# Sorting the edges inside the stage of the attention's inputs, in pieces on DVE, instead of in a stage of its own ahead of it

### What is the reference?

```python
def reference(x, src, dst, ...):          # x (10000, 1024), src and dst (12500,), dst ascending in the data
    ms = jnp.mean(jnp.square(x), axis=-1, keepdims=True)
    y = x * jax.lax.rsqrt(ms + EPS) * rms_w
    y = y @ W_down                         # (1024, 256)
    xl = (y @ Wl).reshape(n, H, D)         # 4 heads of 64
    xr = (y @ Wr).reshape(n, H, D)
    msg = xl[src] + xr[dst]
    act = jnp.where(msg > 0, msg, 0.2 * msg)
    e = jnp.einsum('ehd,hd->eh', act, att)
    m = jax.ops.segment_max(e, dst, num_segments=n)
    p = jnp.exp(e - m[dst])
    ...                                    # sums over the edges of each node, W_up, layernorm,
    ...                                    # then the second network with three layers of segment_sum(h[src], dst)
```

### What was edited?

`place_edges` is gone as a stage. Its loads, constants on POOL and operations on DVE move into `attention_inputs`; the moves stay in SBUF and are no longer stored and loaded. The zeros that the scan adds shrink from 79 tiles to 20, and the operations themselves stay as they were (`make_moves` has those of `place_edges` after the reduction), but the large ones on DVE are cut into pieces of at most 20 tiles (40 for the marking, 25 columns of edges for the last reduction). `sort_edges` puts the pieces between the operations of the first six steps. The helper `run` gets `first`, the number of steps written out ahead of the loop: six on DVE, four on PE. The two matmuls of the counts run on PE inside its step 2 and write a PSUM bank of the outputs `xlr_ps`; the left-right products of tile 3 wait until DVE has copied them. POOL's scatter waits for `placed`, which DVE signals in step 5, and SP reads back the table of pairs at its end.

```diff
+FEW = 20
...
-def run(eng, total, unroll, skew, step, last=0):
-
-
-    for i in range(unroll):
-        step(i, i, 0)
-    with eng.Fori(1, (total - last) // unroll) as q:
+def run(eng, total, unroll, skew, step, last=0, first=0):
+
+
+    first = first or unroll
+    for i in range(first):
+        step(i, i % unroll, i // unroll)
+    with eng.Fori(first // unroll, (total - last) // unroll) as q:
         for u in range(unroll):
             step(eng.snap(q * unroll + u), u, q)
...
-        zeros = sb("zeros", [EP, NARROW_TILES, EC], BF16)
+        zeros = sb("zeros", [EP, FEW, EC], BF16)
...
         SPLITS = 4 + KD
+        TAKEN = 2
...
         def _(sp):
+            sp.dma_start(src_i[:], src.rearrange("(p c) -> p c", p=EP)).then_inc(edges_in, 16)
+            sp.dma_start(dst_i[:], dst.rearrange("(p c) -> p c", p=EP)).then_inc(edges_in, 16)
             sp.dma_start(wd_whole[:], W_down.rearrange("(k p) n -> p k n", p=P)).then_inc(weights_in, 16)
             with nc.allow_non_contiguous_dma("a column of weights"):
                 sp.dma_start(rw[:], rms_w.rearrange("(k p) -> p k", p=P)).then_inc(weights_in, 16)
...
                     sp.dma_start(wlr_whole[:, :, 0:HID], Wl.rearrange("(k p) n -> p k n", p=P)).then_inc(weights_in, 16)
                     sp.dma_start(wlr_whole[:, :, HID:2 * HID], Wr.rearrange("(k p) n -> p k n", p=P)).then_inc(weights_in, 16)
                     sp.dma_start(att_b[:], att.rearrange("h d -> (h d)").partition_broadcast(P)).then_inc(weights_in, 16)
-                    sp.dma_start(moves[:], moves_dram).then_inc(weights_in, 16)
+                    sp.wait_ge(made, 8)
+                    sp.dma_start(packed_dram.rearrange("(p k) c -> p k c", p=P), no_edge[:]).then_inc(blank_out, 16)
+                    sp.dma_start(pointers_dram.rearrange("(p k) c -> p (k c)", p=P), no_node[:].bitcast(I32)).then_inc(blank_out, 16)
 
             run(sp, T, 2, 0, step, last=2)
+            sp.wait_ge(placed, 1)
+            for w in range(2):
+                sp.dma_start(item_tiles_dram[w].rearrange("(p c) -> p c", p=P), item_tile_i[:, w, :]).then_inc(out_done, 16)
+            sp.wait_ge(out_done, 32)
+            with nc.allow_non_contiguous_dma("items and tiles of four pairs side by side"):
+                sp.dma_start(env.pairs[:], item_tiles_dram[:, 0:PAIRS].rearrange("w (q u) -> q w u", u=QUAD)).then_inc(out_done, 16)
+            sp.wait_ge(out_done, 48)
...
                 if j == 0:
                     pe.wait_ge(y_lo.sem, y_lo.after(p))
                 pe.wait_ge(xlr_out.sem, xlr_out.room(t))
+                if isinstance(p, int) and t == 2 * TAKEN - 1:
+                    pe.wait_ge(taken, 1)
                 mm = products(xlr_ps[j][:], lambda a, k: yT[a][:, u, k, j * P:(j + 1) * P], lambda b, k: wlr[b][:, k, :], KH)
                 mm.then_inc(xlr_done.sem, 1)
 
+            def sum_counts():
+                pe.wait_ge(counted, 1)
+                pe.wait_ge(xlr_out.sem, xlr_out.room(2 * TAKEN - 1))
+                nc.tensor.matmul(xlr_ps[1][:, 0:TILES], before[:], count[:], start=True, stop=True)
+                nc.tensor.matmul(xlr_ps[1][:, P:P + TILES], ones[:], count[:], start=True, stop=True).then_inc(summed, 1)
+
+            pe.wait_ge(made, 14)
             turn(0, 0, 0, 0)
             turn(0, 0, 0, 1)
             pe.wait_ge(split, SPLITS)
...
                 for j in range(2):
                     if nxt:
                         turn(p + 1, 1 - u, q + u, j)
+                    if j == 1 and isinstance(p, int) and p == TAKEN:
+                        sum_counts()
                     if inside(p, T):
                         down(p, u, j)
                 for j in range(2):
                     if inside(p - 1, T):
                         left_right(p - 1, 1 - u, j)
 
-            run(pe, T, 2, 1, step, last=2)
+            run(pe, T, 2, 1, step, last=2, first=4)
...
-                wait_apart(act, (weights_in, 96), *readers)
+                wait_apart(act, (weights_in, 80), *readers)
...
+            act.wait_ge(made, 14)
...
+            sort = Chain(stage, dve, "sort_chain", 96)
+            link = sort.link
+
+            def over(lo, hi):
+                return [EP, hi - lo, EC]
+
+            def tiles_of_edges():
+                dve.wait_ge(edges_in, 32)
+                dve.wait_ge(made, 14)
+                link(v.tensor_copy(dst_f[:], dst_i[:]))
+                link(v.tensor_scalar(tile_f[:], dst_f[:], -(P - 1) / 2.0, 1.0 / P, ALU.add, ALU.mult))
+                link(v.tensor_scalar(tile_f[:], tile_f[:], MAGIC, MAGIC, ALU.add, ALU.subtract))
+
+            def mark(lo, hi):
+                link(v.tensor_tensor(onehot[:, lo:hi], tile_f[:].unsqueeze(1).broadcast_to(over(lo, hi)),
+                                     tile_no[:, lo:hi].unsqueeze(2).broadcast_to(over(lo, hi)), ALU.is_equal))
+
+            def count_up(lo, hi):
+                link(v.tensor_tensor_scan(rank[:, lo:hi].rearrange("p t c -> p (t c)"), onehot[:, lo:hi].rearrange("p t c -> p (t c)"),
+                                          zeros[:, 0:hi - lo].rearrange("p t c -> p (t c)"), 0.0, ALU.add, ALU.add))
+
+            def counts():
+                link(v.memset(last[:], 0.0))
+                for lo in range(0, NARROW_TILES, FEW):
+                    hi = min(lo + FEW, NARROW_TILES)
+                    link(v.tensor_copy(last[:, lo + 1:hi], rank[:, lo:hi - 1, EC - 1]))
+                link(v.memset(count[:, NARROW_TILES:TILES], 0.0))
+                link(v.tensor_tensor(count[:, 0:NARROW_TILES], rank[:, :, EC - 1], last[:, 0:NARROW_TILES], ALU.subtract))
+                v.tensor_copy(ones_t[:, 0:1], ones_t[:, 0:1]).then_inc(counted, 1)
+
+            def shifts():
+                dve.wait_ge(summed, 1)
+                link(v.tensor_copy(base[:], xlr_ps[1][:, 0:TILES]))
+                link(v.tensor_copy(total[:], xlr_ps[1][:, P:P + TILES]))
+                v.tensor_copy(ones_t[:, 0:1], ones_t[:, 0:1]).then_inc(taken, 1)
+                dve.wait_ge(taken, 1)
+                link(v.tensor_tensor_scan(ends[:], ones_t[:], total[:], 0.0, ALU.mult, ALU.add))
+                link(v.tensor_tensor(shift[:], ends[:], total[:], ALU.subtract))
+                link(v.tensor_scalar(ends[:], shift[:], -(P - 1) / 2.0, 1.0 / P, ALU.add, ALU.mult))
+                link(v.tensor_scalar(ends[:], ends[:], MAGIC, MAGIC, ALU.add, ALU.subtract))
+                link(v.tensor_tensor(ends[0:EP, :], ends[0:EP, :], tile_no[:], ALU.add))
+                link(v.tensor_copy(env.upto[0:1, 0:NARROW_TILES - 1], ends[0:1, 1:NARROW_TILES]))
+                link(v.scalar_tensor_tensor(shift[:], shift[:], -1.0, base[:], ALU.add, ALU.add))
+                link(v.tensor_tensor(shift[0:EP, :], shift[0:EP, :], last[:], ALU.subtract))
+
+            def move_up(lo, hi):
+                link(v.tensor_tensor(rank[:, lo:hi], rank[:, lo:hi], shift[0:EP, lo:hi].unsqueeze(2).broadcast_to(over(lo, hi)), ALU.add))
+
+            def keep(lo, hi):
+                link(v.tensor_tensor(rank[:, lo:hi], rank[:, lo:hi], onehot[:, lo:hi], ALU.mult))
+
+            def places(lo, hi):
+                link(v.tensor_reduce(packed[:, lo:hi], rank[:, :, lo:hi].rearrange("p t c -> p c t"), AX.X, ALU.add))
+
+            def make_moves():
+                link(v.tensor_scalar(item_f[:], packed[:], -(P - 1) / 2.0, 1.0 / P, ALU.add, ALU.mult))
...
+                v.tensor_copy(item_tile_i[:], item_tile[:]).then_inc(placed, 1)
+
+            def sort_edges(p, part):
+
+                if p == 0 and part == 0:
+                    mark(NARROW_TILES // 2, NARROW_TILES)
+                if p == 0 and part == 1:
+                    count_up(0, FEW)
+                if p == 0 and part == 2:
+                    count_up(FEW, 2 * FEW)
+                if p == 1 and part == 0:
+                    count_up(2 * FEW, 3 * FEW)
+                if p == 1 and part == 1:
+                    count_up(3 * FEW, NARROW_TILES)
+                    counts()
+                if p == TAKEN and part == 1:
+                    shifts()
+                if p == 2 and part == 2:
+                    move_up(0, FEW)
+                    keep(0, FEW)
+                if p == 3 and part == 0:
+                    move_up(FEW, 2 * FEW)
+                    keep(FEW, 2 * FEW)
+                if p == 3 and part == 1:
+                    move_up(2 * FEW, 3 * FEW)
+                    keep(2 * FEW, 3 * FEW)
+                if p == 3 and part == 2:
+                    move_up(3 * FEW, NARROW_TILES)
+                    keep(3 * FEW, NARROW_TILES)
+                if p == 4:
+                    places(part * (EC // 4), (part + 1) * (EC // 4))
+                if p == 5 and part == 0:
+                    places(3 * (EC // 4), EC)
+                if p == 5 and part == 1:
+                    make_moves()
+
+            tiles_of_edges()
+            mark(0, NARROW_TILES // 2)
             rest_x(0, 0, 0)
             rest_x(0, 0, 1)
```

(147 more changed lines are left out.)

### What does the profiler show before the change?

One profiled execution on the slowest core, in us unless ns is written; L12 is line 12 of the kernel. 1 busy time (PEld: TensorE's weight loads), 2 busy tenths in 40 slices (PEclk: granted clock), 3 DMA queues, 4 the chain that ended last, 5 costly groups with the idle time before them and its releaser, 6 DMA issues. The chain is left out here.

```text
span 3477.5 us, 58471 instructions
## 1 busy us (share of the span) xinstructions
PE 2898.7 (83%) x17260; PEld 2421.3 (70%) x17260; DVE 2129.3 (61%) x3875; ACT 1752.8 (50%) x3559; POOL 1463.5 (42%) x1535
## 2 busy tenths in 40 slices
PE   0799992346677999999999879967977986999998
PEld 0799991224456999999999756645755665888886
DVE  7466666888654666656665325723752575777777
ACT  0565650013153444444444446745754664777777
POOL 1677507773281222222222373374357232333333
PEclk9999995568698999999999999999999997999999
DMA  0555534441663333333333233442443343444443
GB/s 6 163 154 157 154 122 136 126 128 50 219 183 117 121 120 118 121 121 118 119 116 113 87 105 100 140 116 86 134 135 103 104 140 125 148 151 151 149 149 139
DMA packets 246428, 438.67 MB, mean 126 GB/s; under 512 B 36748, under 2 KB 165558, under 8 KB 246278
## 3 DMA queue, kind: packets, MB, share of 16 engines
q1 hardware_dynamic: 154518, 284.34, 25.6%
q10 hardware_dynamic: 61840, 87.75, 6.9%
q0 software_dynamic: 29920, 64.64, 6.9%
HBM read 279.34 MB, written 157.06 MB: 125 GB/s over the span
## 5 line engine op out<-in xcount | busy, mean ns | idle before, releaser
L1297 POOL TENSOR_TENSOR mid_x_buf<-mid_x_buf,mid_bd_b 128x256 f32<-128x256 f32 x320 | 237.6, 778 | 665.8 <-ACT mid_xn L1414 665.8
L2036 POOL TENSOR_TENSOR post_x1o<-post_x1b,post_bb_b 128x1024 f32<-128x1024 f32 x80 | 192.3, 2404 | 379.3 <-DMA post_x1b<-x1b_rows 379.3
L1639 PE MATMUL sum_bank<-sum_h_src,sum_sel_l 128*128 x1056 | 266.1, 397 | 94.3 <-SPq L1608 61.7
L1619 POOL DMA_INDIRECT sum_h_src<-h_rows,packed x294 | 283.0, 963 | 89.5 <-issue 84.1
L1856 POOL TENSOR_TENSOR layer_z<-layer_z,weights_nb_b 128x256 f32<-128x256 f32 x240 | 171.8, 748 | 339.5 <-DVE layer_z L1900 339.5
L1639 PEld LDWEIGHTS sum_bank<-sum_h_src,sum_sel_l 128*128 128x128 f32 x1056 | 193.0, 193 | 168.7 <-issue 146.6
L1668 DVE TENSOR_TENSOR sum_sel_l<-iota_row,pointers 128x512 f32<-128x512 f32 x132 | 90.9, 692 | 287.6 <-PE sum_bank L1639 276.5
L1529 DVE TENSOR_TENSOR mid_hidT_lo<-mid_hid,mid_hidT_hi 128x256 fp32r<-128x256 f32 x160 | 93.7, 585 | 241.3 <-ACT mid_hidT_hi L1429 241.3
L1766 PE MATMUL layer_a_ps<-layer_zT,weights_wa 128*128 128x512 f32 x480 | 217.4, 596 | 1.3 <-DVE layer_aT_lo L1870 1.3
L577 DVE TENSOR_TENSOR pre_xT_lo<-pre_xT_ps,pre_xT_hi 128x1024 fp32r<-128x1024 f32 x80 | 98.0, 1225 | 163.5 <-ACT pre_xT_hi L512 163.5
L1255 PE MATMUL mid_w_ps<-mid_xnT_hi,inputs_w_hi 128*128 128x256 f32 x1280 | 181.8, 284 | 1.3 <-DVE mid_xnT_lo L1493 1.0
(11 more groups left out here) (279 smaller groups left out, 8000.9 us busy)
## 6 DMA issues: line engine op xcount, KB each, us to landing
x1b_rows<-mid_x_buf ACTq DMA_DIRECT2D x80, 512.0 KB, 3.4
post_x1b<-x1b_rows SPq DMA_DIRECT2D x80, 512.0 KB, 3.4
pre_x_buf<-in_x_dram SPq DMA_DIRECT2D x79, 512.0 KB, 3.8
mid_x_buf<-in_x_dram SPq DMA_DIRECT2D x79, 512.0 KB, 4.4
out_dram<-post_x1o SPq DMA_DIRECT2D x78, 512.0 KB, 2.6
layer_h_row<-h_rows SPq DMA_DIRECT2D x60, 512.0 KB, 4.4
h_rows<-rows SPq DMA_DIRECT2D x60, 512.0 KB
scores_prow<-pair_pointers SPq DMA_DIRECT2D x44, 256.0 KB, 3.3
```

Of the source, the lines that this page charges most:

```text
L1297: ins = nc.gpsimd.tensor_tensor(x_buf[:, s, n:n + HID], x_buf[:, s, n:n + HID], bd2_b[:, n:n + HID], ALU.add)
L1619: pool.indirect_dma_start(out=h_src[:, i, :], out_offset=None, in_=h_dram, in_offset=bass.IndirectOffsetOnAxis(ap=env.packed[:, i, 0:1], a ...
L1639: nc.tensor.matmul(bank[:, bass.ds(tile & (BANKS - 1), 1), 0:HID], sel[:, k // QUAD % R, u, :], h_src[:, bass.ds(item, 1), :], start=False ...
L2036: nc.gpsimd.tensor_tensor(x1o[:, r, :], x1b[:, u % RB, :], bb_b[:], ALU.add).then_inc(x1o_done.sem, 1)
```

### What were the times without the change?

| what | value |
|---|---|
| time, median of 3 (lowest, highest) | 3482.88 us (3482.82, 3483.78) |
| the profiled execution: time, span | 3479.24 us, 3477.5 us |
| mean granted clock of PE, as a share of full speed | 0.935 |
| PE, DVE, ACT, POOL busy over the span | 83%, 61%, 50%, 42% |
| first DMA issue (edges, on SP); the issue of the second edge load | 0.82 us; 1.26 us |
| POOL's memset of the 7,900 zeros | 1.84 to 8.52 us |
| DVE's first and last operation of the sort | 9.89 us, 75.53 to 75.70 us |
| PE, DVE busy from 0 to 80 us | 1.12 us, 63.2 us |
| granted clock, 0 to 500 us; 520 to 540 us; 900 to 1000 us | 1.00; 0.57; 0.79 |

### Faster or slower?

Run time went down by 1.5%.

| | before | changed |
|---|---|---|
| median of 4 runs (lowest to highest) | 3483.3 us (3482.82 to 3483.78) | 3431.29 us (3427.94 to 3436.88) |
| changed over before | | 0.9852, 95% interval 0.9835 to 0.9869 |
| the profiled execution: time, span | 3479.24 us, 3477.5 us | 3431.28 us, 3429.6 us |
| mean granted clock of PE | 0.935 | 0.935 |
| PE, DVE, ACT, POOL busy | 83%, 61%, 50%, 42% | 85%, 62%, 51%, 43% |

The kernel became faster by 52.0 us, 1.5%. Busy time hardly changed (PE 2898.7 and 2900.4 us, DVE 2129.3 and 2130.0 us): the same work was overlapped.

What follows compares the result with a forecast made beforehand. The prediction took PE to bound the stage at about 10.1 us a step, with DVE limiting the first six steps once it did the sort. Starting 85.4 us earlier less 32 us lost gave -53, so 3430 us, range 3415 to 3447.

Steps and rivals of the forecast that it cites:

- The start: Attention's inputs: loads issued at about 1.6 us, PE's first full step near 23.5 us instead of 108.93, 85.4 us earlier.
- the half of the marking: Start of the fused stage: the first half of the marking, 8.4 / 2 us, fits under the wait for the nodes.
- The load of the six steps: DVE, first six steps: sort near 60 us, own work 34, waiting some 3, together 97 us where PE needs 61.
- What the steps give back: First six steps: 97 us on DVE against PE's 61, about 4 us of lead regained at the end, 32 us lost.
- the dearer case: First six steps: PE, with gaps, at half rate (20.2 us a step) costs about 25 us more, giving 3455 us.
- The scatter: POOL: starts near 121 us instead of 100.79, takes the same 307, ends near 428, hidden before the stage's end near 464.
- The way to a slower kernel: Late scatter takes 2.04 us for 1.54 per instruction, ends near 530 us with the stage: about 3495 us; slower 0.02.
- The size: Whole kernel: -85.4 + 32 = -53 us, so 3430 us; faster 0.96, within 0.2% 0.02, slower 0.02.

### Why was the prediction right?

**Main cause.** The 52.0 us come from work that used to run alone and now runs beside other work. The projections of the nodes start 84.8 us earlier (PE's first full step at 24.15 us for 108.93), and 31.2 us of that are lost again in the first six steps, where DVE does the sort on top of its own work and PE waits for it. The next stage starts 53.6 us earlier. With the sort in the fused stage but in one stretch ahead of the steps the kernel took 3458.46 us against 3484.91, so about half of the gain (26.5 us) is that of the fused stage with nothing hidden. Its parts can be read from that run's trace: DVE starts the sort at 4.98 us for 9.89, since GpSimd writes 2,000 zeros a partition in 1.76 us instead of 7,900 in 6.68 (4.9 us; a separate stage with short zeros, which no run has, might have this part too); the 11.3 us between DVE's last operation of the sort (75.70) and the weight load (87.04), with the stores, the read back of the pairs and the barrier, are gone; from the end of the sort at 72.30 us to PE's first full step at 82.44 are 10.1 us for the 21.9 from the weight load, as the loads, transposes and high parts are done by then (11.8 us); and the sort itself took 67.3 us for 65.8 (-1.5 us), as the scan was cut in four and a few small copies were added. The other 25 us are the hiding of the sort under PE's steps.

**The start.** It was forecast that the first full step would move from 108.93 to about 23.5 us. It moved to 24.15. This held because the distance from the weight load to the first full step was taken as it stood in the trace before (21.9 us; after 22.6), with the half of the marking under it, which fell into DVE's wait for the first tiles: DVE still waited 4.25 us behind it.

**The load of the six steps.** Forecast: 60 us of sort, 34 us of DVE's own work and 3 us of waiting, 97 in all. Measured, from 24.01 us to the end of step 5 on DVE at 121.95: 97.9 us. The sum was right within 1 us by luck: its two parts were off in opposite directions. The sort took about 63 us. Cut into pieces, the same operations took longer in sum; this is the summary of the tile of ranks (op, times, ns smallest/median/largest, starts):

```profile
L531 DVE TENSOR_TENSOR_SCAN pre_rank<-pre_onehot,pre_zeros x4: 4107/4315/4316, 33.9 to 49.9; 125x2000 f32<-125x2000 f32 x3, 125x1900 f32<-125x1900 f32 x1
...
L559 DVE TENSOR_TENSOR pre_rank<-pre_rank,pre_shift x4: 2127/2231/2231, 65.5 to 85.5; 125x2000 f32<-125x2000 f32 x3, 125x1900 f32<-125x1900 f32 x1
L562 DVE TENSOR_TENSOR pre_rank<-pre_rank,pre_onehot x4: 2137/2242/2245, 67.8 to 87.7; 125x2000 f32<-125x2000 f32 x3, 125x1900 f32<-125x1900 f32 x1
L565 DVE TENSOR_REDUCE pre_packed<-pre_rank x4: 3662/3709/3794, 91.0 to 108.7; 125x25 f32<-125x1975 f32 x4
```

The scan took 17.1 us for 16.6 in one piece, moving up and keeping 17.7 for 16.8, and the reduction, in quarters of the columns, 14.9 for 14.0. With all of the sort ahead of the steps the scan, cut in four, took 17.2 us with PE idle beside it, so its extra comes from the cuts. DVE's own work with its gaps was near 32 us and not 34. That the scan costs twice what the other passes do (2.1 ns for each of its elements, 1.06 for the marking) is in the trace on both sides; the Trainium skill, "DVE: opcode table, instruction layouts, handler registers and perf-mode slots", section 6, says that the built-in scan runs at half throughput, and the trace agrees.

**What the steps give back.** Forecast 32 us, measured 31.2. That DVE's time alone set it was an argument then. With the four reductions to places done twice, 14.6 us more on DVE, the kernel took 3445.64 us: this moved the start of the next stage by 15.6 us and the median by 14.4. In the changed kernel DVE shows no wait over 0.2 us between 27.3 and 128.5 us. At the end of step 5 DVE was 36.1 us behind where the shift alone would have put it (121.95 us against 170.65 before, less 84.8), and 4.9 us of that were no loss, as DVE's slack behind PE took them up afterwards; the forecast had 4 us for this.

**Half rate on PE.** The prediction gave a kernel of 3455 us in case PE, with gaps, ran these steps at half rate. PE did fall to half rate, for a short while after each long gap. This is PE's timeline around two gaps, and below it windows around the first (columns: length, busy us of PE, PEld, DVE, ACT and POOL with their instructions, granted clock, DMA share, GB/s):

```profile
78.82 2.07 PE L306 MATMUL pre_y_ps<-pre_xT_hi,pre_wd_hi 128*128 128x256 f32 x8 [4.98 <-DVE pre_xT_lo L491]
80.69 1.58 PE L306 MATMUL pre_y_ps<-pre_xT_lo,pre_wd_hi 128*128 128x256 f32 x8
82.11 1.12 PE L306 MATMUL pre_y_ps<-pre_xT_hi,pre_wd_lo 128*128 128x256 f32 x8
...
91.13 1.09 PE L367 MATMUL pre_xT_ps<-ident,pre_x_buf 128*128 128x128 f32 x8 [1.42 <-DVE pre_xT_lo L491]
97.68 2.08 PE L306 MATMUL pre_y_ps<-pre_xT_hi,pre_wd_hi 128*128 128x256 f32 x8 [5.46 <-DVE pre_xT_lo L491]
```
```profile
68.00:73.80 5.80, 5.80 (x39) 5.06 (x37) 5.73 (x4) 2.77 (x6) 0.00 (x0) 1.00 0.58 188
73.80:79.00 5.20, 0.22 (x2) 0.18 (x2) 5.06 (x7) 3.31 (x5) 0.00 (x0) 0.93 0.27 92
79.00:81.00 2.00, 2.00 (x10) 2.00 (x11) 1.97 (x2) 0.59 (x2) 0.00 (x0) 0.50 0.70 182
82.00:88.00 6.00, 6.00 (x49) 5.78 (x48) 5.83 (x9) 1.80 (x3) 0.00 (x0) 1.00 0.29 87
```

After a gap of 5.0 us eight matmuls of 256 columns take 2.07 us instead of the usual 1.19, with the granted clock at 0.50, which is 1.2 of 2.4 GHz; the third group of eight, at 82.11 us, takes its usual 1.12, with the clock at 1.00. After the gap of 1.42 us at 91.13 nothing falls: eight transposes take 1.09 us where the usual is 1.03. The Trainium skill, "TensorE: Matmul & The Clock Gate", Part 1, says that the gate knows only these two levels and that the lower one follows idleness; the windows of the changed kernel agree. Up to the last gap the half rate cost nothing, since DVE, which was behind, never waited for PE. Only after the last gap, at 115.43 us, is PE the one that is waited for: its 24 matmuls there take 4.7 us instead of the usual 2.95, so at most 1.7 of the 31.2 us are the clock's. So what was wrong about the dearer case is its size: after each of the four long gaps in the steps PE lost 1.3 to 2.0 us, and not the 10 us of a step at half rate.

**The scatter.** Forecast from 121 to about 428 us, hidden. Measured 120.61 to 427.5, with 42 us left before DVE ended the stage. Two of its terms were misread. The scatter before took 309.4 us (100.79 to 410.2) and not the 307 of the forecast; the changed kernel's took 306.9, so that its end came out right was luck. The 2.5 us lie at its start: before, its third to fifth indirect DMA took 1.76, 2.04 and 1.55 us, and none of the first ten in the changed kernel took over 1.5. And the prediction put the end of the stage near 464 us; it came at 469.8. The stage before ended at 523.1, with DVE's last scores (PE's last products end at 519.1), which less 53 is 470. Neither error touched the difference. The way to a slower kernel that the prediction named, a scatter that ends after the stage, is real, but its cause is the start and not the rate: with the sort spread over eighteen steps most indirect DMAs still took 1.18 us, with 0.30 between two, the scatter began at 215.45 us and ended at 520.8, and the kernel took 3485.80 us, the whole gain lost, although PE ran almost without a gap.

**The size.** Forecast -53 us, measured -52.0; the profiled executions differ by 47.9 us, 5.7 less than at the start of the next stage. 2.2 of those 5.7 us go in the stage that sums over the edges (from 867 to 1059 us before) and 2.9 between 2573 and 2874 us; why, in code that is the same on both sides, was not found, and the changed kernel's runs spread over 9 us.

### What carries over to other kernels?

Work of an engine that runs alone is worth moving under a stage that another engine bounds, and the price can be read ahead: the added work, plus the host engine's own work and waits, less the bounding engine's time for the same steps, and less what the host engine's slack takes up afterwards (here 97.9 us less 61.8 and 4.9). Spreading it thinner lowers that price only until the next thing in the chain starts too late. Here a scatter of 307 us hangs on the end of the sort, so the schedule has two walls: the six steps cost 31 us on one side, and eighteen steps cost about 1 us there but made everything wait 84 us for the scatter. The ten steps in between took 3424.05 us, 7 us under the six, which is too little to tell from the spread between runs.

### What did the runs show of the hardware beyond the forecast?

- A piece costs more than its share: four scans of 20 or 19 tiles took 17.1 us for 16.62 in one, four additions 8.8 for 8.39, four reductions of 25 columns 14.9 for 14.0, about 0.1 us a piece in the first two and 0.2 in the last. For the scan the cuts alone do it (17.2 us in four pieces with PE idle); for the other two, the cuts and the engines at work beside DVE weren't taken apart.
- PE's granted clock was 0.50 after gaps of 4.3 to 5.5 us, and behind gaps of 1.0 and 1.4 us eight transposes took 1.06 and 1.09 us, near their usual 1.03; the 24 matmuls of 256 columns behind one of the long gaps took 1.3 us (at 79 us) to 2.0 us (at 50 and 98 us) longer than the 2.95 us of the others.
- The granted clock of the profile can miss a fall, and the durations show it. In the kernel before, PE's first full step comes after a gap of 10.4 us. The clock reads 1.00 from 108.9 to 113 us, but the durations are those of the half rate: eight transposes in 1.97 us and the eight matmuls behind them in 2.06:

```profile
110.55 2.06 PE L415 MATMUL pre_y_ps<-pre_xT_hi,pre_wd_hi 128*128 128x256 f32 x8
```
- The barrier opened 1.0 us after DVE's last operation where DVE ended last (469.82, 470.83), but 3.3 us after POOL's last indirect DMA where the scatter did (520.78, 524.10). The Trainium skill, "Perfetto Trace Analysis", section "DMA Instruction — SWDGE (GPSIMD)", says that the profiled end of such an instruction is the end of writing its descriptors and not of moving the data. The 3.3 us fit that, and no run here took the two apart.
